# Opening stage of a convolution and attention network: read-out by ScalarE, addition by GpSimd, fusing products in row-half pairs

### Which function is being tuned?

```python
def _L0_conv_ref(x, ...):                       # x: (16, 256, 32, 32), group-normed by the caller
    f = relu(einsum('nchw,oc->nohw', x, cw) + conv_b)          # 256 -> 64 channels
    ...                                         # per image and channel: 25 taps Wd, 9 taps W2
    y1 = conv_general_dilated(fr, Wd, (1, 1), [(2, 2), (2, 2)], feature_group_count=N * Cm)
    y1 = y1.reshape(N, Cm, H, W) + adap_bias
    y2 = conv_general_dilated(fr, W2, (1, 1), [(2, 2), (2, 2)], rhs_dilation=(2, 2), feature_group_count=N * Cm)
    y2 = y2.reshape(N, Cm, H, W) + atrous_bias
    y = concatenate([y1, y2], axis=1)
    return einsum('nchw,oc->nohw', y, fuse_w) + fuse_b         # 128 -> 256 channels

x = x + _L0_conv_ref(_gn(x), ...)
x = x + _L1_conv_ref(_gn(x), ...)               # three attention blocks, not touched
```

### Which lines change?

The centre tap of y1 with its bias moves from VectorE to one ScalarE operation (24 taps are left on VectorE). The fused output is read out of PSUM with its bias by ScalarE and added to x by GpSimd, where VectorE did both in one operation; VectorE keeps the statistics. Fusing products use four banks, and products of the two images of a pair, on partitions 0 to 63 and 64 to 127, follow one another. Both images' statistics thus end together, and the first image's store waits for the seventh one instead of the fourth. The features come in the midst of the fusing. Layers 1 and 2 of the scaled weights are made by GpSimd in shares of 16 after the additions of bodies 1 to 6, and SyncE's stores of them stand in bodies 0, 4 and 7. There are two sets of diagonals; what is new lies in a spare part of `state`.

```diff
-    diag = sb(st, "diag", [P, K2, P])
+    diag = [sb(st, "diag", [P, K2, P]), spare[:, 0:K2 * P].rearrange("p (k c) -> p k c", c=P)]
+    fused = [spare[:, 2 * POS + HALF * n:2 * POS + HALF * n + HALF] for n in range(4)]
...
-    small_ps = ps(st, "small_ps", [P, HALF])
     f_ps = ps(st, "f_ps", [P, POS])
     y2_ps = ps(st, "y2_ps", [P, POS])
-    fuse_ps = [ps(st, f"fuse_ps{u}", [P, HALF]) for u in range(2)]
+    fuse_ps = [ps(st, f"fuse_ps{u}", [P, HALF]) for u in range(4)]
+    small_ps = fuse_ps[3]
...
+    STATS_AT = {6 + 2 * n: n for n in range(8)}
+    FC2_LAYER = HT * W_SLOTS
+    FC2_SHARE = FC2_LAYER // 3
+    def quarter(n):
+        return n % 2, n // 4, n // 2 % 2
...
-                if not isinstance(p, int) or p > 1:
+                if p > 1:
+                    sp.wait_ge(xn_ready, 4 * (p - 1))
                     sp.wait_ge(x1_out[u], 16 * (p - u))
                 for par in range(2):
                     sp.dma_start(image_of(p, par), x_img[2 * p + par]).then_inc(xa_in[u], 16)
@@ -294,9 +304,9 @@
             def body(p, u, back, ahead):
                 if ahead:
                     load(p + 1, 1 - u)
-                if isinstance(p, int) and p == N_PAIR - 1:
-                    store_fc2(LAYERS - 1)
-                if isinstance(p, int) and p == N_PAIR:
+                if p in (0, 4, N_PAIR - 1):
+                    store_fc2((p + 3) // 4)
+                if p == N_PAIR:
                     sp.wait_ge(x1_out[u], 8 * N_IMG + 32)
                     sp.wait_ge(x1_out[1 - u], 8 * N_IMG)
@@ -305,22 +315,16 @@
                 if back:
                     for par in range(2):
-                        sp.wait_ge(x1_stats, 8 * (p - 1) + (4 * par + 4))
+                        sp.wait_ge(x1_stats, 8 * (p - 1) + (7 + par))
                         sp.dma_start(x1_d[2 * (p - 1) + par], image_of(p - 1, par)).then_inc(x1_out[1 - u], 16)
...
+            def transform_fc2(n):
+                layer, slot = divmod(n, FC2_LAYER)
+                if slot == 0:
+                    wait_from(pool, fc2_out, 16 * layer)
+                t, w = divmod(slot, W_SLOTS)
+                a = layer * HT + t
+                nc.gpsimd.tensor_scalar(fc2_f[:, slot, :], fc2_in[:, a, :], coef[:, a, w:w + 1], None,
+                                        ALU.mult).then_inc(fc2_ready, 1)
+            for n in range(FC2_LAYER):
+                transform_fc2(n)
+            for p in range(1, N_PAIR + 1):
+                for n in range(8):
+                    par, t, h = quarter(n)
+                    x = pair_of(p - 1)(par, t, slice(HALF * h, HALF * h + HALF))
+                    pool.wait_ge(fuse_out, 8 * p + (n + 1))
+                    nc.gpsimd.tensor_tensor(x, fused[n % 4], x, ALU.add).then_inc(x1_step, 1)
+                for n in range(FC2_SHARE * (p + 2), FC2_SHARE * (p + 3)):
+                    if p < 7:
+                        transform_fc2(n)
...
-                def add(n):
-                    par, t, h = n // 4, n // 2 % 2, n % 2
-                    at = slice(HALF * h, HALF * h + HALF)
-                    x = pair_of(p - 1)(par, t, at)
-                    dve.wait_ge(fuse_full, 8 * p + (n + 1))
-                    nc.vector.scalar_tensor_tensor(x, fuse_ps[n % 2][:], fuse_b[:, t:t + 1], x, ALU.add,
-                                                   ALU.add).then_inc(x1_step, 1)
                 def add_stats(n):
-                    par, t, h = n // 4, n // 2 % 2, n % 2
+                    par, t, h = quarter(n)
                     dve.wait_ge(x1_step, 8 * p + (n + 1))
...
                         dst = y1[u][:, r0:r1, c0:c1]
                         if n == 0:
-                            dve.wait_ge(f_ready, 2 * p + 2)
-                            dve.wait_ge(fuse_full, 8 * p)
-                            nc.vector.tensor_scalar(dst, src, w, y_bias[:, 0:1], ALU.mult,
-                                                    ALU.add).then_inc(y1_taps, 1)
+                            dve.wait_ge(y1_begun, p + 1)
                         else:
-                            dve.wait_ge(y1_taps, K1 * p + n)
-                            nc.vector.scalar_tensor_tensor(dst, src, w, dst, ALU.mult,
-                                                           ALU.add).then_inc(y1_taps, 1)
-                    if back and n in ADD_AT:
-                        add(ADD_AT[n])
-                    if back and n - 1 in ADD_AT:
-                        add_stats(ADD_AT[n - 1])
+                            dve.wait_ge(y1_taps, TAPS * p + n)
+                        nc.vector.scalar_tensor_tensor(dst, src, w, dst, ALU.mult,
+                                                       ALU.add).then_inc(y1_taps, 1)
+                    if back and n in STATS_AT:
+                        add_stats(STATS_AT[n])
...
+                def evict_y2(h):
+                    if h == 0:
+                        act.wait_ge(fuse_full, 8 * p)
+                    act.wait_ge(y2_full, 2 * p + (h + 1))
+                    nc.scalar.activation(y2[u][:, HALF * h:HALF * h + HALF], y2_ps[:, HALF * h:HALF * h + HALF],
+                                         ACT.Identity, bias=y_bias[:, 1:2]).then_inc(y2_ready, 1)
+                def evict_fused(n):
+                    act.wait_ge(fuse_full, 8 * p + (n + 1))
+                    act.wait_ge(x1_step, 8 * p + (n - 3))
+                    t = quarter(n)[1]
+                    nc.scalar.activation(fused[n % 4], fuse_ps[n % 4][:], ACT.Identity,
+                                         bias=fuse_b[:, t:t + 1]).then_inc(fuse_out, 1)
                 if ahead:
...
+                if isinstance(p, int) and p < 0:
+                    act.wait_ge(tap_step, 6 + 3 * N_PAIR)
                 if inside(p):
-                    act.wait_ge(fuse_full, 8 * p)
-                    for h in range(2):
-                        act.wait_ge(y2_full, 2 * p + (h + 1))
-                        nc.scalar.activation(y2[u][:, HALF * h:HALF * h + HALF], y2_ps[:, HALF * h:HALF * h + HALF],
-                                             ACT.Identity, bias=y_bias[:, 1:2]).then_inc(y2_ready, 1)
-                if isinstance(p, int) and p < 0:
-                    act.wait_ge(tap_step, 6 + 3 * N_PAIR)
+                    evict_y2(0)
                 if ahead:
                     for t in range(K2):
-                        last = nc.scalar.activation(diag[:, t, :], ident[:], ACT.Copy,
+                        last = nc.scalar.activation(diag[1 - u][:, t, :], ident[:], ACT.Copy,
                                                     scale=taps[:, bass.ds(p + 1, 1), K1 + t])
                     last.then_inc(diag_ready, 1)
-                    wait_from(act, y1_taps, K1 * p)
-                    act.wait_ge(f_full, p + 2)
-                    for h in range(2):
-                        nc.scalar.activation(f[1 - u][:].rearrange("p a b -> p (a b)")[:, HALF * h:HALF * h + HALF],
-                                             f_ps[:, HALF * h:HALF * h + HALF], ACT.Relu,
-                                             bias=conv_b[:, 0:1]).then_inc(f_ready, 1)
+                for n in range(8):
+                    if back:
+                        evict_fused(n)
+                    if n == 3 and ahead:
+                        wait_from(act, y1_taps, TAPS * p)
+                        act.wait_ge(f_full, p + 2)
+                        for h in range(2):
+                            nc.scalar.activation(
+                                f[1 - u][:].rearrange("p a b -> p (a b)")[:, HALF * h:HALF * h + HALF],
+                                f_ps[:, HALF * h:HALF * h + HALF], ACT.Relu, bias=conv_b[:, 0:1]).then_inc(f_ready, 1)
+                if inside(p):
+                    evict_y2(1)
+                if ahead:
+                    wait_from(act, fuse_full, 8 * p + 8 if not isinstance(p, int) or p >= 0 else 0)
+                    act.wait_ge(f_ready, 2 * p + 4)
+                    nc.scalar.activation(y1[1 - u][:].rearrange("p a b -> p (a b)"),
+                                         f[1 - u][:].rearrange("p a b -> p (a b)"), ACT.Identity,
+                                         bias=y_bias[:, 0:1],
+                                         scale=taps[:, bass.ds(p + 1, 1), center]).then_inc(y1_begun, 1)
...
                 def fuse(n):
                     if n == 0:
-                        pe.wait_ge(y1_taps, K1 * p)
+                        pe.wait_ge(y1_taps, TAPS * p)
                         pe.wait_ge(y2_ready, 2 * p)
-                    par, t, h = n // 4, n // 2 % 2, n % 2
-                    img = slice(CM * par, CM * par + CM)
+                    t, h = n // 2, n % 2
                     at = slice(HALF * h, HALF * h + HALF)
-                    pe.wait_ge(x1_step, 8 * p + (n - 1))
-                    nc.tensor.matmul(fuse_ps[n % 2][:], fuse_w[img, 0, P * t:P * t + P],
-                                     y1[1 - u][:].rearrange("p a b -> p (a b)")[img, at], start=True, stop=False)
```

(64 more changed lines are left out.)

### What did one profiled run look like?

The page is one execution under the profiler, slowest core; times in us unless marked ns, Lnnn a source line. Parts: engine busy times, 40 slices in busy tenths (PEclk is TensorE's granted clock), DMA queues, the critical chain, the costliest instruction groups (busy, mean ns, idle before and its releaser), DMA issues.

```text
span 5026.6 us, 70360 instructions
## 1 busy us (share of the span) xinstructions
PE 4178.9 (83%) x17522; PEld 1490.7 (30%) x17522; DVE 3832.9 (76%) x4911; ACT 3731.6 (74%) x6655; POOL 2365.2 (47%) x3621
## 2 busy tenths in 40 slices
PE   4798687888888888888888888888888888888887
PEld 1233222332232233223223323322332332233234
DVE  7894487778878887887877788778887878888732
ACT  1221388888888888888888888888888888888842
POOL 6300005436544743644564374456437436544754
PEclk9898798999999999999999999999998999999988
DMA  5324222212112121221212121121311212121135
GB/s 204 142 108 188 69 47 54 44 24 45 26 35 36 26 45 25 47 52 31 41 26 43 26 42 29 26 46 24 72 26 34 38 26 44 25 43 29 26 138 201
DMA packets 128910, 283.48 MB, mean 56 GB/s; under 512 B 31088, under 2 KB 37744, under 8 KB 121712
## 3 DMA queue, kind: packets, MB, share of 16 engines
q1 hardware_dynamic: 128624, 280.95, 23.3%
HBM read 189.76 MB, written 91.10 MB: 56 GB/s over the span
## 4 chain that ended last, share of the span: by engine, by line
PE 30%; issue 19%; DVE 14%; ACT 9%; POOL 9%; DMA 5%; SPq 2%; DVEq 1%; ACTq 0%; POOLq 0%
PE bank L1440 8%; PE pv_ps L1472 7%; PE max_ps L1487 5%; DVE neg_max L1242 5%; PE s_ps L1458 4%; ACT max_ps L1175 4%; DMA k_st<-parts_scratch 4%; ACT prob L1165 3%; PE bank L1422 3%; POOL z L1070 3%; POOL z L1018 2%; POOL tmp L1018 2%; DMA parts_scratch<-parts 1%; DVE att L1280 1%; POOL hid L1018 1%
## 5 line engine op out<-in xcount | busy, mean ns | idle before, releaser
L1242 DVE TENSOR_REDUCE neg_max<-max_ps 128x1 f32<-128x1024 f32 x1536 | 1865.7, 1218 | 573.5 <-PE max_ps L1487 523.5
L1165 ACT ACTIVATE prob<-s_ps 128x512 f32<-128x512 f32 x3072 | 1756.0, 612 | 598.8 <-PE s_ps L1458 586.4
L1175 ACT ACTIVATE max_ps<-max_ps,neg_max 128x1024 f32<-128x1024 f32 x1536 | 1698.0, 1105 | 81.2 <-DVE neg_max L1242 79.3
L1487 PE MATMUL max_ps<-k_st,q_st 96*128 96x512 bf16 x3072 | 968.4, 398 | 432.1 <-ACT max_ps L1175 318.7
L1458 PE MATMUL s_ps<-q_st,k_st 99*128 99x512 bf16 x3072 | 1185.0, 396 | 79.2 <-ACT prob L1165 58.9
L1472 PE MATMUL pv_ps<-prob,v_t 128*32 128x512 f32 x6144 | 876.3, 644 | 1.0 <-ACT prob L1165 1.0
L1070 POOL TENSOR_TENSOR z<-tmp 128x256 f32<-128x256 f32 x144 | 101.0, 727 | 1483.2 <-DVE tmp L1331 1481.3
L1458 PEld LDWEIGHTS s_ps<-q_st,k_st 99*128 99x128 bf16 x3072 | 303.1, 99 | 1116.7 <-ACT prob L1165 822.0
L1018 POOL TENSOR_TENSOR tmp<-hid 128x512 f32<-128x512 f32 (+1 forms) x288 | 325.5, 1182 | 654.2 <-ACT hid L1152 639.8
L1280 DVE SCALAR_TENSOR_TENSOR att<-v,w_pe,att 128x496 f32<-128x496 f32 (+3 forms) x768 | 589.5, 768 | 0.1
L1440 PE MATMUL bank<-z,w_fc 128*128 128x256 f32 (+3 forms) x2304 | 516.4, 359 | 46.8 <-DVE v L1308 24.8
(11 more groups left out here) (125 smaller groups left out, 3855.2 us busy)
## 6 DMA issues: line engine op xcount, KB each, us to landing
parts_scratch<-parts SPq DMA_DIRECT2D x48, 768.0 KB, 3.6
q_st<-parts_scratch SPq DMA_DIRECT2D x288, 128.0 KB, 6.2
k_st<-parts_scratch SPq DMA_DIRECT2D x288, 128.0 KB, 6.6
xa<-in_x SPq DMA_DIRECT2D x32, 1024.0 KB, 7.7
norm<-inv_scratch SPq DMA_DIRECT2D x384, 64.0 KB, 2.0
x_scratch<-xa SPq DMA_DIRECT2D x16, 1024.0 KB, 4.1
x<-x_scratch SPq DMA_DIRECT2D x12, 1024.0 KB, 5.5
fc_freq_scratch<-fc_f SPq DMA_DIRECT2D x3, 3072.0 KB, 9.8
```

The costliest lines, as they stand in the source:

```text
L1165: nc.scalar.activation(prob[c % 2][:, h, :], s_ps[i % 2][:], ACT.Exp).then_inc(prob_ready, 1)
L1175: nc.scalar.activation(max_ps[unit % 2][:], max_ps[unit % 2][:], ACT.Exp, bias=neg_max[:, odd, unit:unit + 1], accum_out=row_sum[:, odd, u ...
L1242: nc.vector.tensor_reduce(neg_max[:, odd, unit:unit + 1], max_ps[unit % 2][:], op=ALU.max, axis=AX.X, negate=True).then_inc(max_ready, 1)
L1487: last = nc.tensor.matmul(max_ps[unit % 2][:, keys], q_st[at][0:KQ, h, first:first + P], k_st[at][0:KQ, h, keys], start=True, stop=True)
```

### How fast was the old version?

| what | us |
|---|---|
| median of 3 runs (lowest, highest) | 5023.74 (5019.97, 5028.73) |
| span of the profiled execution | 5026.6 |
| first operation of y1 (L440) of pair 0, pair 3 and pair 7 starts at | 78.8, 206.9, 364.3 |
| first fusing product of the last pair, after its last tap, starts at | 402.9 |
| ScalarE reading 128x512 f32 out of PSUM (L481), mean | 0.68 |
| GpSimd adding 128x512 f32 to 128x512 f32 (L1018, another stage), mean with one other form | 1.18 |
| GpSimd scaling 128x128 f32 (L365), mean from 0 to 60 us; from 82 to 118 us | 0.60; 1.25 |
| busy from 200 to 240 us, of 40 us: PE, DVE, ACT, POOL | 36.2, 38.8, 9.8, 0.0 |

### What was expected?

VectorE was taken to bound the loop over pairs, with a ring of waits holding bodies 2 to 6 at about 42.5 us. Savings of 15 us plus 4 us in the tail made 19 us, hence 5005 us, range 4963 to 5023.

### Faster or slower?

About level: a run takes 0.37% more time than it did.

The changed kernel takes 5045.48 us (median of 20 runs, 5035.19 to 5054.52) against 5027.84 us for the kernel before in the same session (20 runs): a ratio of 1.0037, 95% interval 1.0028 to 1.0045. It is slower by some 18 us, a small loss but outside the noise. Its profiled span is 5052.6 us beside 5026.6 us. The projection stage that follows the opening stage makes its first product at 451.0 us where it made it at 434.9 us, so 16.1 us of the loss are in the opening stage; the other 10 us between the two single spans lie in layers that the change doesn't touch, and the medians differ by little more than the 16 us.

The account below looks back on a forecast made before the run.

Parts of the forecast that it names:

- the 6 us of additions: VectorE's loop over pairs: 8 additions at 0.75 us per pair go; the whole 6 us was not expected as saving.
- The ring: Bodies 2 to 6: late load, normalising, y2 read-out, diagonals delay first addition; 20.5 us, bodies about 42.5, VectorE waiting 9.
- the other half of the ring: Bodies 2 to 6, after VectorE's first statistics: eight statistics and the fourteen taps between them take about 22 us more.
- the plain bodies: Bodies 1 and 7: shorter than before; pair 2 starts near 142 us, pair 7 near 354.5, last tap ends near 388.
- the strongest way to a slower kernel: Additions contending with VectorE and four transfers at once lengthen the ring to 49 us, ending near 5037 us; slower 0.08.
- the idle time before pair 2: Before pair 2 VectorE was busy 28.9 of 40 us; idle time saved as its load no longer waits behind stored weights.
- The tail: Fusing, read-out and addition at the stage's end: about 4 us saved by paired products.
- TensorE and GpSimd would have time to spare: In a body: TensorE has under 33 us once the two images' products overlap; GpSimd's 24 operations of about 1.2 us fit.

### Why was the prediction wrong?

The forecast was 5005 us, faster, with a range of 4963 to 5023 us; the kernel took 5045.48 us and was slower (ratio 1.0037, interval 1.0028 to 1.0045). Below, body p is the time from the last tap of pair p-1 of the images to the last tap of pair p.

**The main cause.** Reading out on ScalarE and adding on GpSimd is what made the kernel slower. With just that put back on VectorE, the rest of the change kept, the kernel took 5000.47 us, 0.9942 of the kernel before. It cost in two ways. Issuing the loads one pair earlier brought the next stage's start forward by 32.8 us, cutting the additions to one of their 512 columns by 37.9 us, and both edits together by 71.1 us, so the two costs add up. One is a ring of waits: fused output is read out behind ScalarE's normalising of a late load, so VectorE stands still for 7.4 to 8.1 us in each of bodies 2 to 6. The other is contention: taps beside an addition take up to 2.0 us instead of 1.2. Where VectorE doesn't wait for additions, this lengthens a body by 5.3 us (40.7 us with the loads moved, 35.4 us with the additions narrowed as well) and so takes back nearly all of the 6 us of additions that VectorE was relieved of. In bodies 2 to 6 of the changed kernel it is 3.7 us. The rest of the 37.9 us is, but for 1 us, the additions' own length: 1.0 us in each of those five bodies and 2.4 us in the tail.

**The ring, right in kind.** The prediction said that the load, issued only after the last statistics, then normalising, y2's read-out and the diagonals, would delay the first addition, and that 20.5 us would pass from the last statistics to the next first ones. The trace shows 20.4 to 21.2 us (240.8 to 262.0 in the body looked at), and VectorE idle for 8.1 us there, where 9 were forecast. With the loads issued one pair earlier, bodies 2 to 6 fell from 46.95 to 40.7 us.

**The step that failed: the other half of the ring and the plain bodies.** The prediction took eight statistics and the fourteen taps between them at about 22 us, with taps at the 1.2 us of the kernel before. They took 26.3 us (262.0 to 288.3), hence 46.95 us a body on average and not 42.5. For the same reason body 7 was put down at 33.5 us and took 39.2, and the taps of pair 2 were to start at 142 us and started at 151.4, as body 1 took 40.6 us. Five times 4.5 us, 9.4 us up to pair 2 and 5.7 us in body 7 make the 37 us by which the last tap was late (425.3 us against the forecast 388). With additions of one column, the stretch from first to last statistics took 22.5 us, body 7 33.5 us and body 1 35.3 us: the price of the work was right, and a term for what the additions do to the taps was missing from the sum.

The prediction named contention only as the strongest way to a slower kernel, there with four transfers at once, for the ring alone, and at low odds. The row it gave for it is one where nearly all of the cost is on GpSimd's side: GpSimd's scaling took 1.25 us beside the taps instead of 0.60, while 128x930 taps took 1.20 us beside the scaling and 1.18 us without it. An addition reads two tensors of SBUF and is 1.23 us long. With the loads moved, additions follow one another about every 2.2 us beside the taps, so that two taps and one statistics operation took 4.36 us (249.99 to 254.35) and about two additions went by; with additions of one column the same stretch took 3.13 us. That is 1.23 us for two additions, 0.6 us for each. Over a body it is 5.3 us for eight, 0.66 us for each, where taking one addition off VectorE saved 0.75 us.

The Trainium skill, "SBUF — State Buffer", section "Who interferes with whom", says that a VectorE instruction with two SBUF inputs contends with a GpSimd instruction that reads SBUF, and that the contention is an exclusive lock. The traces agree that both sides wait: a tap rose from 1.25 to 2.04 us and an addition from 1.23 to 2.22 us. By a strict lock, two taps (2.60 us) and two additions (2.46 us) would need 5.06 us; they took 4.36 us, one statistics operation included, so the measurement shows less than one wholly after the other. The rule would also set taps and scaling against each other, and there too the measurement decides: the cost is on GpSimd's side nearly alone.

**The smaller steps.** That the idle time before pair 2 would go was right: body 1 is 13.3 us shorter although it has contention in it. The tail was put down at 4 us and brought 6.3. That TensorE and GpSimd would have time to spare was right; TensorE's granted clock fell from 0.91 to 0.81 of full speed around 260 us, which was not what held the bodies, since with the loads alone moved it was 0.83 and the bodies were 6.3 us shorter.

**Where the gain is.** What is left with the read-out and addition on VectorE (centre tap on ScalarE, four banks, paired products, spread weights) gives bodies of 38.65 us instead of 39.35, a body 1 of 38.4 us instead of 53.9, a body 2 of 38.7 us instead of 43.7, and a shorter tail. Bodies 1 and 2 are 20.5 of the 29 us, and the trace puts that down to the earlier load of pair 2 (issued at 71.8 us in the changed kernel instead of 135.0), not to relief of VectorE; no run changes that load alone. Relief of VectorE is 0.7 us a body.

### What carries over to other kernels?

Before work is moved from VectorE to GpSimd, look at what VectorE does meanwhile: if its operations read two tensors from SBUF and GpSimd's does too, put into the sum what each of its operations adds to VectorE's. Here it was 0.66 us for each 1.23 us addition, nearly the 0.75 us that moving it had saved, so that little was left to gain even without a wait. Work moved to an engine with idle time lands in that engine's order: see what it stands behind, and whether the engine's idle time is a wait for a late transfer, because then that transfer's lateness passes on to whoever needs the moved work. Moving the load forward is a small edit and shows what such a wait is worth.

### What did the runs show of the hardware?

An addition on GpSimd costs VectorE by what runs beside it. In the tail of the changed kernel no taps run, and eight additions take 9.83 us:

```profile
429.84 9.83 POOL L382 TENSOR_TENSOR xa<-state,xa 128x512 f32<-128x512 f32 x8 [21.60 <-ACT state L485]
...
430.85 1.26 ACT L485 ACTIVATE state<-fuse_ps,fuse_b 128x512 f32<-128x512 f32 x2 [0.51 <-PE fuse_ps L579]
...
432.57 1.26 ACT L485 ACTIVATE state<-fuse_ps,fuse_b 128x512 f32<-128x512 f32 x2 [0.45 <-PE fuse_ps L579]
```

That is 1.23 us each; between taps they take up to 2.23 us, and 1.91 on average over the stage. The statistics, which read one tensor, take 0.69 us with additions and 0.69 us without. Of the 9.8 us that eight additions last alone, the taps of a body pay 3.7 us where VectorE waits for the first addition, and 5.3 us where it doesn't.

The products of the two images, on the upper and the lower 64 partitions, do overlap. In the same rows two fused outputs come every 1.72 us; in the tail of the kernel before, VectorE took one output every 1.72 us (additions starting at 421.49 and 423.21 us). In both stretches TensorE starts products every 0.43 us: two at a time in the changed kernel, one of each image and 0.01 us apart, and single ones in the kernel before.

With neither cost, that is with the loads moved and the additions narrowed, bodies 1 to 6 still take 35.4 us and body 7 33.5 us. Bodies 1 to 6 run in a loop and body 7 is written out. VectorE is idle for 2.2 us ahead of taps in a body of the loop, in steps of 0.14 us behind its register operations, and for 0.5 us in body 7: that is 1.6 of the 1.9 us. The other 0.3 us are longer taps, 29.2 us in sum against 28.9; weights are scaled beside nearly all of bodies 1 to 6 and only a few beside body 7, but no run separates that.

What stays open is how the two engines share their way to SBUF. The runs give the price of an addition beside taps; none tries an addition that reads one tensor only.
